# First products of an eight-core transformer block: high rows times the gate half, then the up half; VectorE makes the first tile's low rows between the roundings of the two halves

## The chip, the cores and the metric

The kernel runs on one Trainium2 chip, on all 8 of its cores, with one launch. Each core works alone and writes its own share of the output. The time is the device time of the slowest core in microseconds (us). The kernel before takes 297.47 us, the median of 3 runs (297.24 to 297.65).

## The reference

The input is 2 sequences of 512 tokens with 512 features, in fp32. Three residual steps follow each other: half a gated feed-forward network, causal grouped-query attention (32 query heads, 8 key/value heads, width 128) with a bias that grows with the square root of the distance, and the same feed-forward step again. Cut to what matters here, with the helper functions of the source folded in:

```python
x = x + 0.5 * ffn(layernorm(x))        # the stage that the change touches
x = x + attention(layernorm(x))
x = x + 0.5 * ffn(layernorm(x))

def ffn(x):                             # inner width 1792
    nx = x * rsqrt(mean(x * x) + eps) * ln_w
    g = nx @ gate_w.T                   # 512 -> 1792
    u = nx @ up_w.T                     # 512 -> 1792
    return (silu(g) * u) @ down_w.T     # 1792 -> 512
```

## The kernel before, in words

Each core holds one whole sequence (512 tokens) for the first feed-forward step and for keys and values, and computes 128 tokens of its own in the attention's queries and in the last step. Every fp32 product is made of three products in a rounded format: each operand is split into a high part (rounded) and a low part (what rounding left), and TensorE adds high by high, low by high and high by low. So each weight and each activation needs a rounding, mostly on ScalarE, and a subtraction that makes the low part, on VectorE or GpSimd. In the page GpSimd is POOL, VectorE is DVE, ScalarE is ACT, TensorE is PE.

The first step works in 14 chunks of 128 inner features. Chunk `c` has a panel `gu` of 128 x 1024 numbers: its first 512 columns are the gate half (m = 0), the others the up half (m = 1). A panel lands in one of five `raw` buffers. The first panel comes in two transfers with semaphores of their own, `gate_in` and `raw_in[0]`. Tokens are taken in 4 tiles of 128 rows. For chunks 0 and 1 the kernel works on the first two tiles (`early`, 256 tokens) and later on the last two (`late`).

The order on each engine is written out by hand, each engine waits on semaphores, and nothing is reordered. Around the change it is this:

- DVE makes the statistics of tiles 0 and 1 (L651, L655), the normalised rows `xn` (L662), then rounds the gate half (L778) and the up half (L780) of the first panel. Each of the two adds one to `first_high`. Then it makes the low rows `n_lo` of tiles 0 and 1, four pieces each (L673), then the statistics of tiles 2 and 3, and low parts of the second panel (L789, L793).
- PE turns each tile of `xn` over (L926), and ACT makes the high rows `n_hi` from that, four pieces a tile (L482). `n_lo` of a tile subtracts these high rows from PE's result: for tile 0 all four pieces of `n_hi` must be there, and for tile 1 the first two pieces of `n_lo` need two.
- POOL makes the low half panels `gu_lo` of the first panel (L412), gate then up. Before the first of them it waits for `xn_done` 2 and for `first_high` 2. Its next work is the `rstd` of tiles 2 and 3 (L385, L388), which DVE needs for `xn` of these tiles.
- PE waits for `first_high` 2, multiplies high rows by high weights for gate and up in turn (`both`, L960), then low rows by high weights (L960 again), then high rows by the low gate half, after `first_low` 1, and by the low up half, after `low_pool_done` 1 (`high_low`, L970). The same for panel 1 follows (`high_high`, L965, after `second_high`, which ACT signals from L558), with the turning of tiles 2 and 3 between. Then come the late tokens (L960 again).

SP issues all loads. A `raw` buffer is loaded again when the low part of its panel is done, so the load of panel `("gu", 4)` waits for POOL's second `gu_lo`.

Of the kernel before, what the change touches and what calls it, by code (L numbers as in the profile page):

```python
# [113 lines left out]
def macaron_program(nc, x_in, w_gu, w_d, w_k, w_v, w_q, w_o, dist_in, out):  # L114
    ctx = ExitStack()
    with ctx:
        def sem(name):
            return ctx.enter_context(nc.semaphore(name))
# [6 lines left out]
        def place(name, shape, dt, at=None):  # L125

            size = 4
            for n in shape[1:]:
                size *= n
            where = cursor[0] if at is None else at  # L130
            if at is None:
                cursor[0] += (size + 31) // 32 * 32
                assert cursor[0] <= base + arena_bytes, (name, cursor[0] - base, arena_bytes)
            return nc.alloc_sbuf_tensor_at(name, shape, dt, offset=where)
# [16 lines left out]
        n_hi = place("n_hi", [P, KT, SEQ], F32R)  # L151
# [6 lines left out]
        gu_hi = [place(f"gu_hi{n}", [P, 2, 2, KT, P], F32R) for n in range(2)]  # L158
# [85 lines left out]
        def turn_parts(idx):  # L244

            if idx == 1:
                return [(bank[1], slice(0, 2)), (bank[7], slice(2, KT))]
            if idx == 2 * QT - 1:
                return [(bank[2], slice(0, 2)), (bank[3], slice(2, KT))]
            return [(turn_bank[idx], slice(0, KT))]  # L250
# [5 lines left out]
        def rows_to(idx):  # L256

            return sum(KT if i < QT else len(turn_parts(i)) for i in range(idx + 1))
        y2_bank, last_pair_bank = bank[6], bank[2:4]

        def vector_stats(idx):
# [11 lines left out]
        xn_done, turned, n_hi_done, n_lo_done, own_copied = (  # L273
            sem(n) for n in ("xn_done", "turned", "n_hi_done", "n_lo_done", "own_copied"))
# [15 lines left out]
        first_high, first_low = sem("first_high"), sem("first_low")  # L290
# [32 lines left out]
        def by_block(t):  # L323

            return t[:, :, :].rearrange("p k (t a r) -> p k t a r", t=QT, a=SHARES)
# [322 lines left out]
        def _(dve):  # L648
# [16 lines left out]
            def n_low(idx):  # L665
                a = idx % QT
                for part, (psum, ks) in enumerate(turn_parts(idx)):
                    dve.wait_ge(n_hi_done, rows_to(idx - 1) + (ks.stop if idx < QT else part + 1))
                    src = psum[:, :].rearrange("p (k n) -> p k n", k=KT)[:, ks, :]
                    if idx < QT:  # L670
                        cols = slice(a * P, (a + 1) * P)
                        for k in range(ks.start, ks.stop):
                            dve.scalar_tensor_tensor(n_lo[:, k, cols], psum[:, k * P:(k + 1) * P], lnw_col[:, k:k + 1],  # L673
                                                     f(n_hi[:, k, cols]), ALU.mult, ALU.subtract).then_inc(n_lo_done, 1)
                    elif a == 0:
                        dve.tensor_tensor(own_lo[:, ks, :], src, f(own_hi[:, ks, :]), ALU.subtract).then_inc(n_lo_done, 1)
                    else:
                        src = psum[:, :].rearrange("p (k t r) -> p k t r", k=KT, t=QT)[:, ks, :, :]
                        dve.tensor_tensor(by_block(n_lo)[:, ks, :, a, :], src, f(by_block(n_hi)[:, ks, :, a, :]),
                                          ALU.subtract).then_inc(n_lo_done, 1)  # L680
# [95 lines left out]
                normalise(a)  # L776
            dve.wait_ge(gate_in, 16)
            dve.tensor_copy(gu_hi[0][:, 0, 0, :, :], raw[0][:, 0:D]).then_inc(first_high, 1)  # L778
            dve.wait_ge(raw_in[0], 16)
            dve.tensor_copy(gu_hi[0][:, 0, 1, :, :], raw[0][:, D:PANEL]).then_inc(first_high, 1)  # L780
            n_low(0)
            n_low(1)
            for a in range(2, QT):
                dve.wait_ge(x_in_sem[a], 16)
# [116 lines left out]
        def _(pe):  # L901
# [27 lines left out]
            def rows_ready(signal, idx, k):  # L929

                starts = [ks.start for _, ks in turn_parts(idx)]
                if idx < QT:
                    pe.wait_ge(signal, rows_to(idx - 1) + k + 1)
                elif k in starts:
                    pe.wait_ge(signal, rows_to(idx - 1) + starts.index(k) + 1)
# [18 lines left out]
            def both(c, weights, rows, tokens, rows_in=None, first=False, last=(False, False)):  # L954

                for k in range(KT):
                    if rows_in is not None:
                        rows_in(k)
                    for m in range(2):
                        pe.matmul((ffn_g, ffn_u)[m][c][:, tokens], weights[0][:, c, m, k, :], rows[:, k, tokens],  # L960
                                  start=first and k == 0, stop=last[m] and k == KT - 1)

            def high_high(c, m, tokens):
                for k in range(KT):
                    pe.matmul((ffn_g, ffn_u)[m][c][:, tokens], gu_hi[0][:, c, m, k, :], n_hi[:, k, tokens], start=k == 0,  # L965
                              stop=False)

# [163 lines left out]
            early, late = slice(0, 2 * P), slice(2 * P, SEQ)  # L1131


            pe.wait_ge(first_high, 2)
            both(0, gu_hi, n_hi, early, lambda k: rows_ready(n_hi_done, 1, k), first=True)
            both(0, gu_hi, n_lo, early, lambda k: rows_ready(n_lo_done, 1, k))
            pe.wait_ge(first_low, 1)
            high_low(0, 0, early)
# [3 lines left out]

            pe.wait_ge(second_high, 1)
            high_high(1, 0, early)
            pe.wait_ge(high_done, 1)
            high_high(1, 1, early)
            both(1, gu_hi, n_lo, early)
            turn(2)
# [207 lines left out]
```

## Time and profile before

| what | value |
|---|---|
| median of 3 runs | 297.47 us (297.24 to 297.65) |
| the profiled execution's own time | 297.92 us |
| its span, slowest core (core 7) | 296.1 us |
| spans of the 8 cores | 294.3 to 296.1 us |
| PE busy | 290.9 us (98%) |
| DVE busy | 133.8 us (45%) |
| ACT busy | 161.6 us (55%) |
| POOL busy | 158.0 us (53%) |
| DMA | 41.68 MB, mean 141 GB/s |

The span runs from the first to the last instruction on a core; the profiled execution took 1.8 us more than its span. Times within the trace count from the span's start. A row of a timeline gives the start, the time from start to end, the engine, the line, the operation, what it writes and reads, the count of instructions merged into it, and in brackets how long the engine was idle before and what ended that. PE's matmuls overlap, so a row's start and the start of the next row tell more than its length.

### The profile page before, as it was taken

The page shows a single profiled execution, that of the slowest core. Times are in us where ns is not written, and L with a number is a line of the kernel's source. Part 1 is how long each engine was busy: PE and PEld are TensorE (multiplying, and loading weights), DVE is VectorE, ACT ScalarE, POOL GpSimd, SP SyncE. Part 2 cuts the span into 40 slices and gives each one's busy share as a digit, 9 for nine tenths or more (in the row PEclk, how much of TensorE's full clock was granted, in tenths as well). Part 3 has the DMA queues.
Part 4 walks back from the last instruction along what each step waited for, and adds up shares of the span by engine and source line. Part 5 has one row for each costly group of instructions (what it writes and reads, how often), then busy time and mean ns, then how long its engine had stood idle before and what let it go on. Part 6 is the DMA issues. An engine that isn't in the chain of part 4 may idle for free.

```text
span 296.1 us, 4097 instructions; the slowest of 8 cores (294.3 to 296.1 us)
## 1 busy us (share of the span) xinstructions
PE 290.9 (98%) x1542; PEld 249.2 (84%) x1542; DVE 133.8 (45%) x286; ACT 161.6 (55%) x315; POOL 158.0 (53%) x88
## 2 busy tenths in 40 slices
PE   8899999999999999999999999999999999999996
PEld 8898888888888888879888898898989898878875
DVE  3774311111111113683456635374536548366573
ACT  2467242333535443245695777748865758686451
POOL 3536725266876852236098097715955274479300
PEclk9999999999999999999999999999999999999999
DMA  6965514234353744003146339460857246248901
GB/s 149 293 233 189 179 59 142 71 111 118 130 200 107 198 136 142 2 0 90 54 139 170 118 101 263 136 213 20 256 152 205 81 142 216 71 147 252 277 35 35
DMA packets 12115, 41.68 MB, mean 141 GB/s; under 512 B 1344, under 2 KB 1600, under 8 KB 12096
## 3 DMA queue, kind: packets, MB, share of 16 engines
q1 hardware_dynamic: 12096, 41.43, 45.3%
q8 instruction: 12, 0.20, 0.3%
q14 instruction: 7, 0.06, 0.1%
HBM read 41.16 MB, written 0.26 MB: 140 GB/s over the span
## 4 chain that ended last, share of the span: by engine, by line
PE 88%; DMA 5%; POOL 3%; DVE 1%; ACT 1%; SPq 0%; issue 0%; ACTq 0%
PE bank L903 22%; PE bank L905 22%; PE bank L904 22%; POOL gu_lo L398 3%; PE bank L1072 3%; PE bank L1107 3%; DMA raw<-w_d_dram 3%; PE bank L1112 2%; PE bank L1108 2%; DMA raw<-w_gu_dram 2%; PE bank L960 2%; PE bank L1087 1%; PE bank L1095 1%; PE bank L1031 1%; PE bank L970 1%; PE bank L926 1%
## 5 line engine op out<-in xcount | busy, mean ns | idle before, releaser
L398 POOL TENSOR_TENSOR gu_lo<-raw,gu_hi 128x1024 fp32r<-128x1024 f32 x18 | 46.1, 2569 | 43.5 <-ACT gu_hi L473 43.5
L398 POOL TENSOR_TENSOR wq_lo<-raw,wq_hi 128x1024 fp32r<-128x1024 f32 x16 | 38.6, 2432 | 36.9 <-ACT wq_hi L473 36.9
L903 PE MATMUL bank<-n_hi,gu_hi 128*128 128x512 f32 (+1 forms) x104 | 39.6, 381 | 0.0
L904 PE MATMUL bank<-n_lo,gu_hi 128*128 128x512 f32 (+1 forms) x104 | 39.6, 381 | 0.0
L905 PE MATMUL bank<-n_hi,gu_lo 128*128 128x512 f32 (+1 forms) x104 | 39.6, 381 | 0.0
L695 DVE TENSOR_TENSOR hf<-bank,silu 128x512 f32<-128x512 f32 x14 | 9.7, 690 | 65.6 <-ACT silu L493 65.6
L493 ACT ACTIVATE silu<-bank 128x512 f32<-128x512 f32 x14 | 8.4, 599 | 47.6 <-PE bank L905 46.8
L903 PE MATMUL bank<-d_hi,h_hi 128*128 128x512 f32 (+1 forms) x72 | 28.3, 392 | 0.0
L905 PE MATMUL bank<-d_hi,h_lo 128*128 128x512 f32 (+1 forms) x72 | 27.7, 384 | 0.0
L904 PE MATMUL bank<-d_lo,h_hi 128*128 128x512 f32 (+1 forms) x72 | 27.6, 384 | 0.0
L473 ACT CAST gu_hi<-raw 128x1024 fp32r<-128x1024 f32 x22 | 23.0, 1054 | 4.8 <-DMA raw<-w_gu_dram 4.8
L905 PEld LDWEIGHTS bank<-n_hi,gu_lo 128*128 128x128 f32 x104 | 19.6, 188 | 3.8
L904 PEld LDWEIGHTS bank<-n_lo,gu_hi 128*128 128x128 f32 x104 | 19.6, 188 | 3.7
L903 PEld LDWEIGHTS bank<-n_hi,gu_hi 128*128 128x128 f32 x104 | 19.6, 188 | 3.7
L530 ACT ACTIVATE scores<-scores,neg_max 128x512 f32<-128x512 f32 (+3 forms) x32 | 17.8, 560 | 6.7 <-DVE neg_max L737 6.7
L737 DVE CUSTOM_DVE_ANT_0 scores<-bank,dist 128x512 f32<-128x512 f32 (+3 forms) x32 | 14.3, 485 | 11.9 <-PE bank L905 11.9
L754 DVE TENSOR_TENSOR pt_lo<-bank,pt_hi 128x512 fp32r<-128x512 f32 (+2 forms) x24 | 13.2, 554 | 13.6 <-ACT pt_hi L539 13.3
L903 PE MATMUL bank<-wv_hi,n_hi 128*128 128x256 f32 x64 | 18.1, 284 | 0.0
L905 PE MATMUL bank<-wv_hi,n_lo 128*128 128x256 f32 x64 | 18.1, 283 | 0.0
L904 PE MATMUL bank<-wv_lo,n_hi 128*128 128x256 f32 x64 | 18.1, 283 | 0.0
L398 POOL TENSOR_TENSOR wo_lo<-raw,wo_hi 128x1024 fp32r<-128x1024 f32 x7 | 16.8, 2397 | 0.0
L473 ACT CAST wq_hi<-raw 128x1024 fp32r<-128x1024 f32 x16 | 16.3, 1071 | 0.0
(179 smaller groups left out, 739.2 us busy)
## 6 DMA issues: line engine op xcount, KB each, us to landing
raw<-w_gu_dram SPq DMA_DIRECT2D x23, 512.0 KB, 4.2
raw<-w_q_dram SPq DMA_DIRECT2D x16, 512.0 KB, 4.0
raw<-w_o_dram SPq DMA_DIRECT2D x16, 512.0 KB, 4.3
raw<-w_d_dram SPq DMA_DIRECT2D x12, 512.0 KB, 5.3
raw<-w_k_dram SPq DMA_DIRECT2D x4, 512.0 KB, 4.3
raw<-w_v_dram SPq DMA_DIRECT2D x4, 512.0 KB, 3.6
x_others<-x_dram SPq DMA_DIRECT2D x3, 256.0 KB, 7.3
raw<-w_gu_dram SPq DMA_DIRECT2D x2, 256.0 KB, 5.8
```

The costliest lines, as they stand in the source:

```text
L398: pool.tensor_tensor(lo, raw[w % RING][:, :], f(hi), ALU.subtract).then_inc(low_pool_done, 1)
L473: act.copy(panel_parts(panel)[0], raw[w % RING][:, :]).then_inc(high_done, 1)
L493: act.activation(silu[c % 2][:, :], ffn_g[c % 2][:, :], ACT.Silu).then_inc(silu_done, 1)
L530: act.activation(s, s, ACT.Exp, bias=neg_max[:, g % 2, t:t + 1], scale=-1.0, accum_out=row_sum[:, g % 2, t:t + 1]).then_inc(exp_done, 1)
L695: dve.tensor_tensor(hf[c % 2][:, :], ffn_u[c % 2][:, :], silu[c % 2][:, :], ALU.mult).then_inc(h_done, 1)
L737: dve.tensor_tensor_reduce(scores[g % 2][:, SCORE_AT[t]:SCORE_AT[t + 1]], s_bank[u % 2][:, 0:w], dist[:, SEQ - w:SEQ], SCALE * 2.0 ** -g, ...
L754: dve.tensor_tensor(pt_lo[g % 2][:, part], pt_bank[(3 * g + n) % 2][:, 0:PT_AT[n + 1] - PT_AT[n]], f(pt_hi[g % 2][:, part]), ALU.subtract) ...
L903: pe.matmul(dst, w_hi, m_hi, start=first, stop=False)
L904: pe.matmul(dst, w_hi, m_lo, start=False, stop=False)
L905: return pe.matmul(dst, w_lo, m_hi, start=False, stop=last)
L1072: ins = pe.transpose(dst[:, at * P:(at + 1) * P], scores[g % 2][:, SCORE_AT[t] + j * P:SCORE_AT[t] + (j + 1) * P], ident[:, :])
L1107: pe.matmul(y_bank[:, :], flat(o_hi[g % 2], h), w_hi[:, h, :], start=False, stop=False, skip_group_check=True)
```

## The change

DVE makes the four pieces of `n_lo` of tile 0 before it rounds the up half, not after. PE no longer waits for both roundings before its first product: it waits for the gate half and multiplies all four pieces of high rows by it, each as ACT finishes it, then waits for the up half and multiplies the same rows by that. POOL's code, its waits, and the order on ACT and SP are as before.

```diff
@@ vector
             dve.wait_ge(gate_in, 16)
             dve.tensor_copy(gu_hi[0][:, 0, 0, :, :], raw[0][:, 0:D]).then_inc(first_high, 1)
+            n_low(0)
             dve.wait_ge(raw_in[0], 16)
             dve.tensor_copy(gu_hi[0][:, 0, 1, :, :], raw[0][:, D:PANEL]).then_inc(first_high, 1)
-            n_low(0)
             n_low(1)
@@ tensor
-            def high_high(c, m, tokens):
+            def high_high(c, m, tokens, rows_in=None):
                 for k in range(KT):
+                    if rows_in is not None:
+                        rows_in(k)
                     pe.matmul((ffn_g, ffn_u)[m][c][:, tokens], gu_hi[0][:, c, m, k, :], n_hi[:, k, tokens], start=k == 0,
                               stop=False)
@@ tensor
+            pe.wait_ge(first_high, 1)
+            high_high(0, 0, early, lambda k: rows_ready(n_hi_done, 1, k))
             pe.wait_ge(first_high, 2)
-            both(0, gu_hi, n_hi, early, lambda k: rows_ready(n_hi_done, 1, k), first=True)
+            high_high(0, 1, early)
             both(0, gu_hi, n_lo, early, lambda k: rows_ready(n_lo_done, 1, k))
```

On DVE, from the rounding of the gate half on: `gu_hi_70` is the first panel's high part, `raw_65` the buffer it landed in. One piece of the difference, with the semaphores that each row waits for:

```order
 L778 CAST gu_hi_70<-raw_65 128x512 [waits gate_in]
-L780 CAST gu_hi_70<-raw_65 128x512 [waits raw_in0]
 L673 SCALAR_TENSOR_TENSOR n_lo<-bank,x_and_lnw,n_hi 128x128 [waits n_hi_done]
 L673 SCALAR_TENSOR_TENSOR n_lo<-bank,x_and_lnw,n_hi 128x128 x3
+L781 CAST gu_hi_70<-raw_65 128x512 [waits raw_in0]
```

The rounding of the up half (L780 before, L781 now) has moved behind the four instructions that make tile 0's low rows, the first of which waits for ACT.

On PE, the first products of the kernel before, after the last warm-up matmuls:

```order
L960 MATMUL bank<-n_hi,gu_hi_70 128x256 [waits n_hi_done,first_high]
L960 MATMUL bank<-n_hi,gu_hi_70 128x256
L960 MATMUL bank<-n_hi,gu_hi_70 128x256 [waits n_hi_done]
L960 MATMUL bank<-n_hi,gu_hi_70 128x256
L960 MATMUL bank<-n_hi,gu_hi_70 128x256 [waits n_hi_done]
L960 MATMUL bank<-n_hi,gu_hi_70 128x256
L960 MATMUL bank<-n_hi,gu_hi_70 128x256 [waits n_hi_done]
L960 MATMUL bank<-n_hi,gu_hi_70 128x256
L960 MATMUL bank<-n_lo,gu_hi_70 128x256 [waits n_lo_done]
```

The same place in the changed kernel:

```order
L967 MATMUL bank<-n_hi,gu_hi_70 128x256 [waits n_hi_done,first_high]
L967 MATMUL bank<-n_hi,gu_hi_70 128x256 [waits n_hi_done] x3
L967 MATMUL bank<-n_hi,gu_hi_70 128x256 [waits first_high]
L967 MATMUL bank<-n_hi,gu_hi_70 128x256 x3
L960 MATMUL bank<-n_lo,gu_hi_70 128x256 [waits n_lo_done]
```

The same eight matmuls stand there, four for the gate half and then four for the up half; the wait for the second rounding has moved from the first to the fifth. In the changed kernel's lines L967 is `high_high`, which was L965, and L972 is `high_low`, which was L970.

## Rows read from the trace of the kernel before

**Rows 1.** The cores: span and mean granted clock of TensorE.

```profile
core 2: 295.2 us, clock 1.000
...
core 5: 294.6 us, clock 1.000
...
core 7: 296.1 us, clock 1.000
```

**Rows 2.** The waits of PE, core 7: total, times, longest, in us.

```profile
PE bank L960 <- DVE gu_hi L780: 0.9, 1, 0.9
PE bank L1266 <- DVE h L879: 0.3, 1, 0.3
```

**Rows 3.** Timeline of core 7, 7 to 18 us, around the change.

```profile
7.57 2.18 ACT L482 ACTIVATE n_hi<-bank,x_and_lnw 128x128 fp32r<-128x128 f32 x8 [5.29 <-PE bank L926]
...
9.24 0.43 DVE L780 CAST gu_hi<-raw 128x512 fp32r<-128x512 f32 x1 [1.47 <-DMA raw<-w_gu_dram]
9.59 2.15 DVE L673 SCALAR_TENSOR_TENSOR n_lo<-bank,x_and_lnw,n_hi 128x128 fp32r<-128x128 f32 x8
...
9.72 1.21 PE L960 MATMUL bank<-n_hi,gu_hi 128*128 128x256 f32 x8 [0.93 <-DVE gu_hi L780]
9.81 2.54 POOL L412 TENSOR_TENSOR gu_lo<-raw,gu_hi 128x512 fp32r<-128x512 f32 x2 [2.96 <-DVE gu_hi L780]
...
11.65 0.68 DVE L651 BATCH_NORM_STATS2 stat<-x_others 128x6 f32<-128x512 f32 x1
...
12.05 0.62 ACT L558 CAST gu_hi<-raw 128x512 fp32r<-128x512 f32 x1 [2.30 <-DMA raw<-w_gu_dram]
12.13 1.11 PE L970 MATMUL bank<-n_hi,gu_lo 128*128 128x256 f32 x8
...
13.09 1.12 PE L965 MATMUL bank<-n_hi,gu_hi 128*128 128x256 f32 x8
...
17.10 1.16 PE L960 MATMUL bank<-n_hi,gu_hi 128*128 128x256 f32 x7
```

**Rows 4.** Timeline of core 7, near 281 us: a late transfer.

```profile
281.35 1.05 ACT L473 CAST d_hi<-raw 128x1024 fp32r<-128x1024 f32 x1 [1.10 <-DMA raw<-w_d_dram]
```

**Rows 5.** Timeline of core 5, the same stage.

```profile
7.58 2.18 ACT L482 ACTIVATE n_hi<-bank,x_and_lnw 128x128 fp32r<-128x128 f32 x8 [5.30 <-PE bank L926]
...
8.76 2.16 DVE L673 SCALAR_TENSOR_TENSOR n_lo<-bank,x_and_lnw,n_hi 128x128 fp32r<-128x128 f32 x8 [0.27 <-ACT n_hi L482]
...
12.27 1.12 PE L965 MATMUL bank<-n_hi,gu_hi 128*128 128x256 f32 x8
```

**Rows 6.** Timeline of core 2, the same stage.

```profile
7.56 2.18 ACT L482 ACTIVATE n_hi<-bank,x_and_lnw 128x128 fp32r<-128x128 f32 x8 [5.28 <-PE bank L926]
...
12.60 1.26 PE L965 MATMUL bank<-n_hi,gu_hi 128*128 128x256 f32 x8
```

**Rows 7.** Timeline of core 7: rstd, rows and low parts behind POOL's gu_lo.

```profile
12.64 0.19 POOL L385 TENSOR_SCALAR spread<-moments 128x1 f32<-128x1 f32 x1 [0.29 <-DVE moments L655]
...
12.92 0.55 POOL L388 TENSOR_TENSOR rstd<-spread,half_power 128x1 f32<-128x1 f32 x1
...
14.00 0.68 DVE L789 TENSOR_TENSOR gu_lo<-raw,gu_hi 128x512 fp32r<-128x512 f32 x1
...
14.22 0.88 POOL L388 TENSOR_TENSOR rstd<-spread,half_power 128x1 f32<-128x1 f32 x1
...
15.13 0.55 DVE L662 TENSOR_SCALAR xn<-x_others,moments,rstd 128x512 f32<-128x512 f32 x1 [0.45 <-POOL rstd L388]
...
15.60 0.68 DVE L793 TENSOR_TENSOR gu_lo<-raw,gu_hi 128x512 fp32r<-128x512 f32 x1
...
16.34 0.74 PE L970 MATMUL bank<-n_hi,gu_lo 128*128 128x256 f32 x4
```

**Rows 8.** Busy time by engine, then PE's granted clock, DMA share, GB/s.

```profile
9.00:10.00 1.00, 0.28 (x2) 0.28 (x3) 0.76 (x3) 0.75 (x3) 0.19 (x1) 1.00 1.12 295
```

## The prediction

> **What bounds the kernel now.** I read the spans of the cores first. Core 7 ends last, at 296.1 us; cores 2 and 5 end at 295.2 and 294.6, all at full granted clock [rows 1]. The metric is the slowest core, so the question is what makes core 7 late and whether the change touches that. The waits of PE answer it: on core 7 PE, busy 98% of the span, waits 0.9 us for DVE's rounding of the up half, and after that only once more, 0.3 us near the end [rows 2]. Between these nothing gives it room: a start that is late at 17 us stays late. The timeline of the first 18 us shows the wait. ACT makes the eight pieces of high rows from 7.57 to 9.75. The up half lands so late that DVE rounds it from 9.24 to 9.67, and PE starts at 9.72, POOL at 9.81 [rows 3]. From there PE runs without a gap to its first product with the second panel at 13.09 (L965), and that start orders all that follows: core 7 ends 296.1 - 13.09 = 283.0 us after it, core 2 295.2 - 12.60 = 282.6, core 5 294.6 - 12.27 = 282.3 [rows 1, 3, 5, 6]. Core 7's larger remainder is its wait at L1266, where a panel of down weights landed late [rows 2, 4]. So I compute the start of L965 after the change, core by core.
>
> **The change part by part, on core 7.**
>
> *PE's first products.* The four gate products no longer wait for the up half. ACT's pieces of tile 1 come by 9.75, so the gate products run from about 9.0 to 9.8, at ACT's pace, in what was PE's wait of 0.93 us [rows 3]. The count of matmuls is the same. This can give at most that wait, 0.93, and gives nothing if something later on PE's path is late.
>
> *The low rows of tile 0.* They wait for all four pieces of high rows. On core 5, where nothing else held DVE, they started 8.76 - 7.58 = 1.18 us after ACT's first piece [rows 5]. On core 7 that is 7.57 + 1.18 = 8.75, against 9.59 before. Eight pieces hold DVE from 9.59 to 11.65, 2.06 us, so four take 1.03 [rows 3].
>
> *The rounding of the up half.* It now stands behind them: 8.75 + 1.03 = 9.78, though its data allow 9.24. It ends at 9.78 + 0.43 = 10.21, which is 0.54 later than before. DVE's own sum is no larger, and the low rows of tile 1 end near 11.2, 0.5 sooner than before. But two others wait for this rounding.
>
> *POOL.* It still waits for both roundings before it starts even the gate half's low part. Before it started 0.14 after the rounding (9.67 to 9.81) and took 2.54 for both halves [rows 3]. Now: 10.21 + 0.14 = 10.35, first low half at 11.62, second at 12.89, against 12.35 before. The cover: before, PE needed the second half only in the middle of L970, at 12.13 + 0.96 / 2 = 12.61, so POOL had 0.26 us of room (L970 to L965 is 0.96). The delay of 0.54 is twice the room.
>
> *PE's path.* The up products start at 10.26 and end near 10.8, the products with low rows near 11.7, the first four of `high_low` near 12.2. Then PE waits for POOL: 12.89 and 0.05 for the signal (DVE's took 9.67 to 9.72) is 12.94. The trace has no wait of PE for POOL here; POOL's rstd, ending at 15.10, released DVE at 15.13 [rows 7], and a rounding reached POOL in 0.14, so the signal costs 0.03 to 0.14 and I keep 0.05. The last four products take 0.48, and the first after a wait 0.09 more (L960's eight after a wait 1.21, L965's 1.12). The second panel's product starts at 12.94 + 0.57 = 13.51, against 13.09: **0.42 us later**. All that was won at 9.0 to 9.7 stands in front of this wait and is lost in it.
>
> *What is queued behind.* ACT's rounding of the second panel is done at 12.67 and is not late [rows 3]. POOL's rstd of tile 2, queued behind its low halves, starts near 12.92 in place of 12.64; with 0.28 to the second instruction and 0.55 for that it ends at 13.75. Rows of tile 2 follow at 13.78, then DVE's first low part of panel 1, 0.47 behind them as 15.60 is behind 15.13: 14.25 to 14.93. The rstd of tile 3 took 0.88 us where that of tile 2 took 0.55; it ran beside a DVE subtraction and ended at 15.10, 0.42 after it [rows 7]. So I take 14.93 + 0.42 = 15.35 for its end, 15.38 for the rows of tile 3, and 15.85 to 16.53 for DVE's second low part. PE wants it 16.34 - 13.09 = 3.25 after L965, at 16.76. Room 0.23, no cost. The load of panel ("gu", 4) is issued 0.54 later, many microseconds before chunk 4 is due; I cost it at nothing.
>
> On that room a rule bears. The Trainium skill, "SBUF — State Buffer", in its summary of rules, says that a VectorE operation with two SBUF inputs and a GpSimd operation that reads SBUF block each other fully, whoever comes first. The 0.88 against 0.55 agrees with that. By the rule the hold comes again, since both operations move together, and the room is 0.23; without it 0.56. The sum is the same by both; the rule raises the chance of the third rival.
>
> **The sum.** On core 7 +0.42, so 297.92 + 0.42 = 298.34 for the profiled execution. The others: the start of L965 is now ACT's first piece plus 1.18 + 1.03 + 0.43 + 0.14 + 2.54 + 0.05 + 0.57 = 5.94, when the up half lands before DVE is free. Core 2: 7.56 + 5.94 = 13.50, 0.90 later; its end 296.1. Core 5: 13.52, 1.25 later; its end 295.8. So cores that were early lose most and all cores meet near 296; core 7 stays last at 296.5. The runs' median is 0.45 below the profiled execution, about what core 7's second wait costs (0.34 us and its consequences), so I take them for runs in which the up half was late but no such wait came. There the slowest core also loses about 0.42: 297.47 + 0.42 = 297.9, the forecast.
>
> **The rivals.**
>
> *First, more is lost: the slowest core of a usual execution is one like core 2.* If the up half lands on all cores as on core 2, the last core before starts L965 at 12.6 and after at 13.5: +0.90, 298.4. For it: cores 2 and 5 start L965 by 12.6 here [rows 5, 6]. Against it: such an execution would have a span of 295.2 and a time near 297.0, under the lowest of the three runs, 297.24. Halfway, +0.65, 298.1, is likelier than the full price.
>
> *Second, faster: POOL's second low half is not what PE waits for.* Should POOL finish by 12.1, or its 2.54 fall as it runs beside other DVE work than before, PE would be bound by ACT's rounding of panel 1, at 12.67 + 0.05 = 12.72, and win 0.37: 297.1. The point at which it decides is the rounding of the up half at 9.6 or sooner with POOL's time also shorter by some 0.2. Against it: POOL's start is tied to the rounding, and the four low rows in front of it are tied to ACT. A weaker form: where the up half lands after 9.78 the rounding isn't delayed, PE gains some 0.1.
>
> *Third, the chain of rstd, rows and low part ends later than the room of 0.23 allows.* If POOL's and DVE's holds fall in another order, one hold of 0.33 is added: 0.1 us past PE's need, 298.0. By a second hold, 298.3.
>
> *Fourth, nothing at the end: core 7's late wait absorbs the delay.* The wait at L1266 hangs on a transfer; if that comes when it comes, PE arrives 0.34 later at no cost, and +0.42 becomes +0.1, 297.6. Against it: the median runs probably lack that wait, and SP's loads shift with PE.
>
> *Fifth, the clock.* PE now waits 0.7 us near 12.3 and trickles before. In 9 to 10 us it was busy 0.28 of the time and was granted 1.00 [rows 8]. I give a drop 0.02; its price would be a microsecond or more.
>
> **How the numbers follow.** A measurement of this kernel can tell about 0.2% from no change, 0.6 us. Chances: the forecast 0.46, the first rival 0.30, the second 0.08, the third 0.05, the fourth 0.09, the fifth 0.02. Slower by over 0.6 us (above 298.07): most of the first rival, 0.24, the upper edge of the forecast's spread, 0.11, half of the third and the fifth, 0.05; together 0.40. Faster by over 0.6: 0.04, since even the second rival in full gives 0.37. Within: 0.56. The range reaches from the second and fourth rivals' edge, 297.3, to the first's full price, 298.45. The forecast's own range is 297.7 to 298.15.
>
> **What would show it.** In the changed kernel's trace: the first product with the gate half near 9.0 and no longer behind the up half; L781 directly behind four low rows, about 2.2 us after ACT's first piece, on every core; POOL's gu_lo ending 5.3 after ACT's first piece; and a new wait of PE, 0.5 to 0.8 us, at `high_low` for POOL's gu_lo, just before L967 of panel 1. The cores' spans should lie closer together. It is wrong if PE has no wait for POOL, if L967 of panel 1 starts before 13.1 on the last core, or if a new wait appears between 14 and 17 us.

## The result and the profile after

The changed kernel takes 298.12 us (median of 8 runs, 297.83 to 298.65), the kernel before 297.36 (8 runs, 296.75 to 298.01). The ratio is 1.0028, with a 95% interval of 1.0017 to 1.0039: 0.5 to 1.2 us slower. The profiled execution took 298.02 us. All comparisons here leave out executions in which the cores of a die ran at a lower clock.

The cores of the changed kernel, span and mean granted clock, against [rows 1]:

```profile
core 2: 295.6 us, clock 0.999
...
core 4: 296.2 us, clock 0.999
core 5: 295.6 us, clock 1.000
core 6: 296.1 us, clock 1.000
core 7: 295.4 us, clock 1.000
```

The early cores have become late: core 5 ended at 294.6 before. Core 7, last in the profile before at 296.1, now ends with the first. The eight spans lie within 0.8 us of each other (295.4 to 296.2), where they lay within 1.8. What PE waits for on the slowest core, against [rows 2]:

```profile
PE bank L972 <- POOL gu_lo L412: 0.5, 1, 0.5
PE bank L1270 <- DVE h L879: 0.5, 1, 0.5
```

The wait for the up half's rounding is gone, and one for POOL's `gu_lo` stands in its place. The wait at L1270 is the one near the end that core 7 had at L1266. The timeline of that core (4), in the form of [rows 3]; L967 is the high product of both panels, L972 the product with low weights:

```profile
7.13 2.17 ACT L482 ACTIVATE n_hi<-bank,x_and_lnw 128x128 fp32r<-128x128 f32 x8 [4.85 <-PE bank L926]
...
8.31 1.12 DVE L673 SCALAR_TENSOR_TENSOR n_lo<-bank,x_and_lnw,n_hi 128x128 fp32r<-128x128 f32 x4 [0.45 <-ACT n_hi L482]
8.68 1.89 PE L967 MATMUL bank<-n_hi,gu_hi 128*128 128x256 f32 x8
9.35 0.42 DVE L781 CAST gu_hi<-raw 128x512 fp32r<-128x512 f32 x1
...
9.91 2.54 POOL L412 TENSOR_TENSOR gu_lo<-raw,gu_hi 128x512 fp32r<-128x512 f32 x2 [2.97 <-DVE gu_hi L781]
...
11.36 0.65 PE L972 MATMUL bank<-n_hi,gu_lo 128*128 128x256 f32 x4
...
12.50 0.73 PE L972 MATMUL bank<-n_hi,gu_lo 128*128 128x256 f32 x4 [0.49 <-POOL gu_lo L412]
...
13.07 1.11 PE L967 MATMUL bank<-n_hi,gu_hi 128*128 128x256 f32 x8
13.39 0.55 DVE L662 TENSOR_SCALAR xn<-x_others,moments,rstd 128x512 f32<-128x512 f32 x1 [0.87 <-POOL rstd L388]
...
13.71 0.63 POOL L388 TENSOR_TENSOR rstd<-spread,half_power 128x1 f32<-128x1 f32 x1
...
17.07 1.16 PE L960 MATMUL bank<-n_hi,gu_hi 128*128 128x256 f32 x7
```

PE starts at 8.68, before the up half is rounded (9.35). It reaches the low gate half at 11.36 and then stands still for 0.49 us until POOL's second half ends at 12.45. All times follow ACT's first piece at 7.13: the rounding 2.22 behind it, POOL's end 5.32, the second panel 5.94. The chain of waits of that core, followed back from its last instruction, names the same engines in order (start, length, what):

```profile
7.13 1.15 ACT n_hi L482 x4
8.28 0.03 issue
8.31 1.12 DVE n_lo L673 x4
9.43 0.34 DVE gu_hi L781
...
9.91 2.55 POOL gu_lo L412 x2
12.46 0.04 issue
12.50 0.73 PE bank L972 x4
```

### The profile page after: what moved, and what is told of

Read it like the earlier page. It is cut to its first block, busy times and chain, and to the rows that moved or that the text cites. A ratio compares the mean times of both kernels' runs of the same rounds, so it can differ in the third digit from the quotient of the medians.

```text
span 296.1 us, 4097 instructions; the slowest of 8 cores (295.4 to 296.2 us)
## 1 busy us (share of the span) xinstructions
PE 291.4 (98%) x1542; PEld 249.6 (84%) x1542; DVE 134.0 (45%) x286; ACT 161.5 (55%) x315; POOL 157.6 (53%) x88
## 4 chain that ended last, share of the span: by engine, by line
PE 96%; ACT 1%; POOL 1%; DVE 1%; issue 0%; POOLq 0%; ACTq 0%
PE bank L903 24%; PE bank L905 24%; PE bank L904 24%; PE bank L1074 3%; PE bank L1109 3%; PE bank L1114 2%; PE bank L1110 2%; PE bank L1121 2%; PE bank L1089 1%; PE bank L1097 1%; PE bank L1033 1%; PE bank L960 1%; PE bank L926 1%; ACT n_hi L482 1%; POOL gu_lo L412 1%; PE bank L1091 1%
```

## The experiments

For each kernel I give the start of the second panel's first product behind ACT's first piece of `n_hi`, its **lead time**, and what it does to the time. In the profile of the kernel before the eight cores' lead times are 4.68, 5.16, 5.04, 4.68, 4.96, 4.69, 4.68 and 5.52, 4.93 in the mean; in the changed kernel all lie at 5.94 to 5.96. From there to the end a core needs 282.3 to 282.6 us in either kernel, unless it meets a wait like that at L1266. The lead time leaves out when ACT's first piece comes; in the changed kernel's profile that is 6.99 to 7.73 us, and it too decides which core ends last. The mean over the eight spans and over all runs of a kernel is quieter than the slowest core's time, so I give that too ("mean span").

My theory was that POOL's start behind the delayed second rounding is the whole loss. The rivals were that DVE's order or PE's order costs by itself.

### POOL's wait split

```diff
-            pool.wait_ge(first_high, 2)
             for m in range(2):
+                pool.wait_ge(first_high, m + 1)
                 ins = pool.tensor_tensor(gu_lo[0][:, 0, m, :, :], ...
```

> The changed kernel, with one edit: POOL waits for the first rounding alone before the low part of the gate half, and for the second only before the low part of the up half. Theory (PE's new wait for POOL, fed by the delayed rounding, is the loss): POOL's gate half runs early, its up half ends 0.14 + 1.29 after the rounding of the up half, about 4.1 us after ACT's first piece in place of 5.3; the 0.50 us wait of PE before the second half of L972 is gone, the second panel's first product starts about 5.2 after ACT's first piece in place of 5.95, and the time falls by 0.7 to 0.8, to that of the kernel before (297.2 to 297.5, ratio to before 1.000 within 0.001). Rival (the loss is in DVE's order itself or in PE's gate products at ACT's pace, and POOL only shows it): another wait of the same size takes the place, from n_lo or the up half, and the time stays at 1.0025 of before.

Lead time 5.17 to 5.19 on all eight cores, no wait of PE for POOL. The time is 297.49 against 297.15 for the kernel before on the same chip (ratio 1.0013, 1.0003 to 1.0024), mean span 295.09 against 294.75. Core 7 of this kernel:

```profile
6.88 2.18 ACT L482 ACTIVATE n_hi<-bank,x_and_lnw 128x128 fp32r<-128x128 f32 x8 [4.60 <-PE bank L926]
...
7.72 1.27 POOL L412 TENSOR_TENSOR gu_lo<-raw,gu_hi 128x512 fp32r<-128x512 f32 x1 [1.37 <-DVE gu_hi L778]
...
9.10 0.42 DVE L781 CAST gu_hi<-raw 128x512 fp32r<-128x512 f32 x1
...
9.60 1.30 POOL L412 TENSOR_TENSOR gu_lo<-raw,gu_hi 128x512 fp32r<-128x512 f32 x1 [0.60 <-DVE gu_hi L781]
...
11.09 1.12 PE L972 MATMUL bank<-n_hi,gu_lo 128*128 128x256 f32 x8
...
12.05 1.12 PE L967 MATMUL bank<-n_hi,gu_hi 128*128 128x256 f32 x8
```

POOL's two halves now stand apart, and PE's eight products with low weights run in one piece. So POOL's late start is worth 5.95 - 5.18 = 0.77 us of lead time. The rest, 5.18 - 4.93 = 0.25 in the mean and 0.5 on a core whose up half had been early (4.68), is not POOL's. It goes with the place of the rounding itself: it starts 2.22 behind ACT's first piece, where it started 0.93 behind it in the mean before, and ends at 2.64; only then can PE run its 20 products that lead to the second panel (up half, low rows, low weights), from 2.69 to 5.18 without a gap. I had expected the time to fall by 0.7 to 0.8, to that of the kernel before, and missed it: it fell by 0.6 from the changed kernel's 298.12, and by 0.4 from the 297.92 that the next section has on this chip, and the interval lies above 1. My theory that POOL's start is the whole loss is wrong by this part.

### DVE's part alone, PE's part alone

The first has DVE's `n_low(0)` between the roundings and PE as before; the second has PE's two `high_high` calls and DVE as before.

> The kernel before with DVE's part of the change alone: the low rows of the first tile between the two roundings; PE waits for both roundings before its first product, as before. Theory: PE starts its first product about 2.7 us after ACT's first piece, ends its products with low rows near 4.7 and meets POOL's second low half at 5.3 all the same, so its wait for POOL shrinks to 0.1 or nothing and the second panel starts at 5.95, as in the changed kernel: ratio to before 1.0025 (298.1). Rival (PE's earlier gate products give back part of what DVE's order costs): slower than the changed kernel by the 0.4 to 0.7 us that they were earlier, ratio 1.004 to 1.005.

Ratio 1.0028 (1.0015 to 1.0040), 297.92 against 297.15 (four runs only), mean span 295.70 against 294.75. Lead time 5.95 to 5.98 on seven cores, 6.18 on one. Core 7:

```profile
9.63 0.42 DVE L781 CAST gu_hi<-raw 128x512 fp32r<-128x512 f32 x1
10.10 1.22 PE L960 MATMUL bank<-n_hi,gu_hi 128*128 128x256 f32 x8 [1.42 <-DVE gu_hi L781]
10.19 2.55 POOL L412 TENSOR_TENSOR gu_lo<-raw,gu_hi 128x512 fp32r<-128x512 f32 x2 [3.25 <-DVE gu_hi L781]
...
13.36 1.11 PE L965 MATMUL bank<-n_hi,gu_hi 128*128 128x256 f32 x8
```

PE waits 1.42 us here where the changed kernel had begun to multiply, and the second panel starts no later. DVE's edit is the whole loss, and PE's edit gives back nothing of it: what it wins stands in front of the wait for POOL.

> The changed kernel with DVE's order of before: both roundings, then the low rows of both tiles; PE multiplies the gate half first, then the up half. Theory: POOL starts behind the up half's rounding as before, and PE's start of the second panel is set by the low rows and by POOL: on cores whose up half lands early nothing changes (about 4.7 after ACT's first piece), on those whose up half is late PE gains at most 0.1 to 0.25 us. Time 0 to 0.2 below before: ratio 0.9993 to 1.000. Rival (the loss is in PE's order, four products at ACT's pace): ratio about 1.0025 here and 1.000 in the run with DVE's part alone.

Ratio 1.0004 (0.9995 to 1.0013), 297.20 against 297.15, mean span 294.81 against 294.75. PE's edit alone costs nothing and wins nothing that these runs show. Five cores have a lead time of 4.83 to 4.85, where cores with an early up half had 4.68: four products at ACT's pace and then four more end 0.15 later than eight in turn. Core 3:

```profile
7.53 2.17 ACT L482 ACTIVATE n_hi<-bank,x_and_lnw 128x128 fp32r<-128x128 f32 x8 [5.24 <-PE bank L926]
...
12.36 1.12 PE L967 MATMUL bank<-n_hi,gu_hi 128*128 128x256 f32 x8
```

### Twice the dose

`n_low(0)` and `n_low(1)` both ahead of the up half's rounding.

> The changed kernel with the dose doubled: all eight low rows of tiles 0 and 1 stand ahead of the rounding of the up half. Theory: the rounding starts 1.03 us later, 3.24 after ACT's first piece, POOL and PE's wait follow one for one, the second panel starts at 5.95 + 1.03 = 6.98 on every core, and the time is 1.0 above the changed kernel, near 299.1, ratio to before 1.006 to 1.0065. Rival (another cover exists, so that the delay isn't passed on in full): second panel under 6.7 or time under 298.7.

Lead time 6.96 to 6.99 on seven cores, 1.03 above the changed kernel's 5.95: four more low rows are passed on in full, and there is no other cover. Ratio 1.0068 (1.0053 to 1.0083, five runs): 299.99 against 297.93 on that chip, which is not the chip of the runs above, mean span 297.25 against 295.20, a rise of 2.05. Not all of that is lead time. In 10 of the 40 core spans of these runs the mean granted clock was 0.994, as on core 3 of the profile (told at the end), against 1 in 224 in the kernel before; those ten end at 297.9 in the mean, the other thirty at 297.0, a rise of 1.84. The lead times give 1.60 against the mean of 5.38 that this chip's own profile of the kernel before has (next section), and 2.05 only against the 4.93 of the first profile. Core 0, where PE waits twice:

```profile
10.85 0.41 DVE L782 CAST gu_hi<-raw 128x512 fp32r<-128x512 f32 x1
11.32 0.73 PE L967 MATMUL bank<-n_hi,gu_hi 128*128 128x256 f32 x4 [1.11 <-DVE gu_hi L782]
11.41 2.53 POOL L412 TENSOR_TENSOR gu_lo<-raw,gu_hi 128x512 fp32r<-128x512 f32 x2 [4.63 <-DVE gu_hi L782]
...
14.00 0.74 PE L972 MATMUL bank<-n_hi,gu_lo 128*128 128x256 f32 x4 [0.49 <-POOL gu_lo L412]
```

### The kernel before again, and with POOL's wait split

> The kernel before, unchanged, profiled a second time with the spans of all its cores. What is asked: whether the execution on which the forecast was built (core 7 with its up half rounded at 9.24) was a usual one. If it was, one core of this profile too starts the second panel 5.2 to 5.5 us after ACT's first piece, and the slowest span is 295.5 to 296.1. If it was not (the loss measured, 0.76, is 0.34 more than core 7's 0.42), all or nearly all cores start it at 4.7 to 5.1, and the slowest spans of most runs are 295.0 to 295.5.

Same kernel, ratio 1.0003 (0.9982 to 1.0024). Lead times 4.69 to 6.09, 5.38 in the mean, and on this chip the slowest span is 296.0 in the median of the runs. On the chip of the first experiments it is 295.2 (31 runs, and only 2 of them reach the 296.1 of the profile before). So both answers occur: how late the slowest core is differs from run to run and from chip to chip. The up half is not the only late transfer: on core 4 PE waited 0.54 and on core 7 0.28 for ACT's rounding of the second panel, which had landed late (lead times 5.37 and 6.02). Core 3, rounding 2.25 behind ACT's first piece, was later than the changed kernel makes any core:

```profile
7.14 2.17 ACT L482 ACTIVATE n_hi<-bank,x_and_lnw 128x128 fp32r<-128x128 f32 x8 [4.86 <-PE bank L926]
...
9.39 0.43 DVE L780 CAST gu_hi<-raw 128x512 fp32r<-128x512 f32 x1 [0.32 <-DMA raw<-w_gu_dram]
...
13.23 1.12 PE L965 MATMUL bank<-n_hi,gu_hi 128*128 128x256 f32 x8
```

> The kernel before with POOL's wait split alone: the gate half's low part after the first rounding, the up half's after the second. Theory (POOL is on PE's path only where the second rounding is held back): nothing to gain, the low rows of tiles 0 and 1 set PE's path here; second panel at 4.68 on cores with an early up half, at about U + 3.85 on the others, ratio 1.000 within 0.001. Rival (POOL's single start costs time in any order): ratio 0.9985 or less. A small loss is possible where POOL's first subtraction and DVE's rounding of the up half, side by side now, hold each other.

Ratio 1.0016 (0.9998 to 1.0034), mean span 295.44 against 295.20: no gain. The interval reaches 1, so the small loss that was named as possible isn't shown by the time, but its cause stands in the traces. On five of the eight cores the rounding of the up half took 0.62 to 1.44 us in place of 0.42. Core 3:

```profile
8.06 1.27 POOL L412 TENSOR_TENSOR gu_lo<-raw,gu_hi 128x512 fp32r<-128x512 f32 x1 [1.06 <-DVE gu_hi L778]
8.30 1.31 DVE L780 CAST gu_hi<-raw 128x512 fp32r<-128x512 f32 x1 [0.38 <-DMA raw<-w_gu_dram]
...
9.53 2.15 DVE L673 SCALAR_TENSOR_TENSOR n_lo<-bank,x_and_lnw,n_hi 128x128 fp32r<-128x128 f32 x8
```

The rounding began while POOL subtracted and ended 0.28 after POOL did (9.33); on all five cores it ended 0.28 to 0.29 after POOL, whenever it had begun, so it was held to POOL's end. In the changed order with the same split it starts after POOL's first half on core 7 (9.10, POOL until 8.99) and takes 0.42.

### The low gate half early

POOL's wait split, and PE's order around the up half:

```diff
+            pe.wait_ge(first_low, 1)
+            high_low(0, 0, early, last=False)
             pe.wait_ge(first_high, 2)
             high_high(0, 1, early)
-            both(0, gu_hi, n_lo, early, lambda k: rows_ready(n_lo_done, 1, k))
-            pe.wait_ge(first_low, 1)
-            high_low(0, 0, early)
+            both(0, gu_hi, n_lo, early, lambda k: rows_ready(n_lo_done, 1, k), last=(True, False))
```

> The changed kernel with POOL's wait split as in the first run, and PE's product with the low gate half moved ahead of the up half's first product, where PE waits for ACT and for the second rounding. Theory: PE multiplies gate high and gate low one after the other till about 2.8 us after ACT's first piece, the up half's high from 2.7, low rows to about 4.2, and the low up half, ready at 4.1, till 4.7: the second panel starts 4.7 to 4.8 after ACT's first piece whether the up half lands early or late. The kernel before does that only where the up half is early (4.69) and needs up to 5.5 where it is late. So the slowest core gains 0.3 to 0.7: ratio to before 0.998 to 0.999. What may end last instead is ACT's rounding of the second panel, whose transfer lands at 10 to 12 us. Rival (DVE's delayed rounding costs by itself, whatever POOL does): ratio 1.001 or more.

Ratio 0.9997 (0.9988 to 1.0006), mean span 294.80 against 294.75. Lead time 4.82 to 4.85 on six cores, 4.93 and 5.04 on two. This repairs the change in full, 1.1 us of lead time, and shows that neither POOL nor the late rounding has to cost anything once PE has other work in front of it. But it doesn't beat the kernel before: the 0.3 to 0.7 expected on the slowest core did not come. On core 4 the next thing is late:

```profile
12.15 1.12 PE L967 MATMUL bank<-n_hi,gu_hi 128*128 128x256 f32 x8
...
12.79 0.69 DVE L651 BATCH_NORM_STATS2 stat<-x_others 128x6 f32<-128x512 f32 x1 [1.00 <-DMA x_others<-x_dram]
...
14.28 0.88 POOL L388 TENSOR_TENSOR rstd<-spread,half_power 128x1 f32<-128x1 f32 x1
...
15.80 0.66 PE L926 MATMUL bank<-ident,xn 128*128 128x128 f32 x4 [0.25 <-DVE xn L662]
```

Tile 3 lands at 12.8, its rstd takes 0.88, and PE waits for its rows: the third rival of the prediction, which a faster start brings forward.

> The run with the low gate half early, with one more edit: DVE makes the low part of the second panel's gate half before the statistics of tile 3, where it sat idle for the landing of that tile, and no longer beside POOL's rstd of tile 3. Theory: there the second panel starts 4.84 after ACT's first piece on all cores, but on a core whose tile 3 landed at 12.8 the late tokens' first product was 0.8 later than its start allows, since rstd of tile 3 took 0.88 beside DVE's subtraction. Here rstd takes 0.55 and these cores gain up to 0.3; a core whose second panel lands late may lose as much, since DVE then waits for it ahead of tile 3. Time 0 to 0.3 below that run, ratio to before 0.9985 to 1.000. If the wait is set by tile 3's landing alone, nothing changes.

Ratio 0.9998 (0.9989 to 1.0007), mean span 295.07 against 295.20. The rstd of tile 3 does take 0.55 now on every core, but the rstd of tile 2 takes 0.88 to 1.00 on three of them, beside the subtraction that was moved there. No gain over the kernel before is shown; the run that it was to improve on was made on another chip.

> The kernel with POOL's wait split and PE's low gate product early once more, beside the changed kernel's run. Theory: its second panel starts at 4.84 on every core, so it equals the kernel before where landings are early (0.9997 in its first run) and beats it where they are late: mean of the cores' spans 0 to 0.3 below before, time 1.0 below the changed kernel in the mean of the cores, 0.7 to 1.0 in the time.

Ratio 0.9998 (0.9966 to 1.0030), lead time 4.83 to 4.85 on six cores. The mean span is 296.66 against 296.54 for the kernel before, so the gain that I expected over it where landings are late is again not shown. Against the changed kernel, run beside it, its mean span is 1.1 shorter, where 1.0 was expected. On cores 3 and 7, where the gate half had landed late and POOL was still at its first half, the rounding took 0.54 and 0.66, and the lead times are 5.03 and 5.13.

### The up half landing later

These kernels, and the run above, were measured on a third chip. It granted all of them, the kernel before too, a mean clock near 0.99, and the times lie 3 us higher, so the lead times tell more here than the times. In both kernels SP issues tile 2's load ahead of the up half's:

```diff
-            sp.dma_start(raw[0][:, D:PANEL], w_gu[0][:, D:PANEL]).then_inc(raw_in[0], 16)
             sp.dma_start(x_tile(2), x_rows[:, 2, 0:D]).then_inc(x_in_sem[2], 16)
+            sp.dma_start(raw[0][:, D:PANEL], w_gu[0][:, D:PANEL]).then_inc(raw_in[0], 16)
```

> The kernel before with one edit on SP: the load of tile 2 is issued ahead of the load of the up half. Theory (the kernel before is as late as its latest up half; the changed one is not, up to 2.2 us after ACT's first piece): the up half lands 0.5 to 1 us later on every core, the second panel starts 3.85 after its rounding starts, 5.2 to 6.0 after ACT's first piece in place of 4.7 to 5.2, and the time rises by 0.4 to 0.9, ratio to before 1.0015 to 1.003. Rival (the landing of the up half isn't what spreads the cores): ratio under 1.001.

> The changed kernel with the same edit on SP. Theory: DVE makes its low rows while the up half lands, so the rounding still starts 2.21 after ACT's first piece where it lands by then; the second panel stays at 5.95 and the time stays within 0.2 of the changed kernel's, so the gap between these two runs is under 0.4 where it was 0.76 without the edit. Rival: it rises as much as the kernel before does.

> The changed kernel, unchanged, with the spans of all cores of every run beside those of the kernel before on the same chip. Theory: the mean over the cores' spans rises by the mean of 5.95 less what each core needed before (4.7 to 5.5): 0.8 to 1.05 us. The slowest core's span rises by less, 0.4 to 0.8, since the start no longer follows each core's landing: 0.75 on a chip whose slowest span before is 295.2, 0.3 to 0.5 on one where it is 296.0.

The kernel before with the edit: ratio 1.0113 (1.0074 to 1.0151, three runs), lead times 5.57 to 6.24 on six cores, 5.06 on one that landed early and 7.68 on one (its clock fell, told below). The changed kernel with the edit: ratio to before 1.0037 (1.0006 to 1.0067), lead time 5.94 to 6.00 on all cores. The changed kernel without it: 1.0045 (1.0023 to 1.0067), lead time 5.94 to 5.97. The mean spans are 298.37, 297.95 and 297.79, and 296.54 for the kernel before. So the changed kernel doesn't follow the landing (0.16 in the mean), and the kernel before does, by its lead times. Two sizes were missed. The first was missed by far: 3.1 us against 0.4 to 0.9, with three runs and a mean clock of 0.987 against 0.992, too little to say how much is the landing's. And the unedited changed kernel lost 1.25 in the mean span and 1.05 in the time, where 0.8 to 1.05 and 0.4 to 0.8 were expected. Its lead times are those of its first profile. Its mean clock was 0.991 against 0.992, which on 298 us is some 0.3 us, an estimate; the rest stays open. One core of the edited changed kernel:

```profile
7.70 2.17 ACT L482 ACTIVATE n_hi<-bank,x_and_lnw 128x128 fp32r<-128x128 f32 x8 [5.42 <-PE bank L926]
...
9.92 0.42 DVE L781 CAST gu_hi<-raw 128x512 fp32r<-128x512 f32 x1
...
13.65 1.12 PE L967 MATMUL bank<-n_hi,gu_hi 128*128 128x256 f32 x8
```

## Why the prediction was partly right

**Mechanism and lead time: right.** The prediction put the rounding 2.21 behind ACT's first piece, POOL's end 5.32 and the second panel 5.94. Measured on eight cores: 2.21 to 2.22, 5.31 to 5.33 and 5.94 to 5.96. The new wait of PE for POOL was to be 0.5 to 0.8 us; it is 0.49 to 0.51, at the lower edge. The signal from POOL to PE was taken as 0.05 and is 0.05. One sign was put badly: L967 of panel 1 was not to start before 13.1 on the last core, and on core 4, which ended last, it starts at 13.07. That is a clock time and not a lead time; ACT's first piece came at 7.13 there and not at 7.57, and core 4 is last only by its wait near the end.

**PE's early products: right.** They start at 8.5 to 9.3 and win nothing; DVE's part alone gives the same ratio and, on seven cores, the same lead time within 0.03.

**What is queued behind: right in effect.** The chain of rstd and rows did not reach PE. The hold that I carried over did not come in full: the rstd of tile 3 took 0.63 on core 4, not 0.88, since tile 3's moments were ready early and it started ahead of DVE's subtraction by 0.14.

**The sum: the term of the kernel before was mis-sized.** The prediction took 0.42 from core 7 of one execution, whose lead time of 5.52 was the longest of the eight, and carried it over to the median of the runs. In the sum the lead time of the slowest core before was the wrong term, not that after. Over all cores the loss is 5.95 - 4.93 = 1.02; the mean spans give 0.95 for DVE's part alone, 295.70 - 294.75. The slowest core loses less than that, and the cores do meet as the prediction said, but it loses 0.76 to 0.8 and not 0.42, since in a usual run of the first experiments' chip the slowest span is 295.2. What the lead times were in those runs isn't on record, only their spans. So the loss lies between the forecast's 0.42 and the first rival's full 0.90, near its halfway case of 0.65 and 298.1. That 298.12 still lies in the forecast's own range, 297.7 to 298.15, is in part luck: the kernel before came out 0.11 below the median that the sum began with.

**Why the first rival was put too low.** I argued that spans of 295.2 would give a time near 297.0, under the lowest of three runs. Three runs were too few for that: in 31 later ones the median is 297.15 and the lowest 296.75. The chance of 0.40 for slower by over 0.2% was the second of the three, and by the medians that is what happened.

**The second and the fourth rival** did not occur: POOL took 2.53 to 2.55 as before, and in the profiled executions a late wait near the end stayed with one core, adding 0.7 us to core 4.

## What to carry to other kernels

When an instruction is moved in front of another, list every engine that waits for the one moved back, and how much room each has: here POOL had about 0.25 to 0.75 us, by core, and was given 0.5 to 1.9. On eight cores, price a change on all of them, in more than one execution, and then take the slowest; the one that was last in a single profile may be the one that loses least. Starting an engine earlier is worth nothing as long as the same later wait ends last. And a split wait gave back only part of the loss here; the whole came back when the waiting engine was also given other work first.

## What the runs showed of the hardware

**TensorE's clock fell on one core in eight after like waits.** With twice the dose every core's PE waited about 1.1 us near 11.3, right after four products at ACT's pace. On core 3 alone of the profiled execution the granted clock then fell to half, its 1.2 GHz level; the stretches 11 to 12, 12 to 13 and 13 to 14 us (the clock is the third number from the end):

```profile
11.00:12.00 1.00, 0.73 (x4) 0.73 (x5) 0.96 (x3) 0.46 (x1) 0.64 (x1) 0.81 0.96 350
12.00:13.00 1.00, 1.00 (x7) 1.00 (x6) 0.77 (x3) 0.69 (x2) 1.00 (x2) 0.50 0.97 324
13.00:14.00 1.00, 1.00 (x7) 1.00 (x6) 0.14 (x1) 0.00 (x0) 0.92 (x2) 0.50 1.01 356
```

Its lead time is 7.71 against 6.98 on the other seven: 0.73 us. In the kernel before with the late up half it fell on core 2, where PE waited 1.73 us until 10.20, and was back by 16; lead time 7.68, some 1.3 us more than the 3.85 behind its rounding gives. The other cores of that kernel, with waits of up to 1.6 us, kept the full clock in this stage. With DVE's part alone PE waited 1.1 to 1.7 us at the same place, with no product of the first panel ahead of the wait, and none of the 32 core spans has a mean clock under 0.999; those runs were on another chip, so what decides stays open. The prediction gave such a drop 0.02 and a price of a microsecond; the changed kernel, with 0.5 us, never showed it in its profiles.

**A rounding on VectorE is held by GpSimd's subtraction**, 1.31 us in place of 0.42, where it starts second. The Trainium skill, "SBUF — State Buffer", in its section "Who interferes with whom", says that a cast in a two-port mode and a GpSimd operation share one pair of ports, that the first to start keeps it, and that the other stops fully. The traces of POOL's split wait in the kernel before agree: up to 1.44 us, always to 0.28 or 0.29 after POOL's end. With a split wait the rounding is therefore better placed behind the low rows, by when POOL has mostly finished its first half.
